# Two-layer transformer on eight cores: in the second attention, the reciprocal of an item's softmax sums is issued before the next item's value and sum matmuls

## The chip, the cores and the metric

The kernel runs on the 8 cores of one Trainium2 chip. Every core computes one of the eight sequences of the batch by itself, with all the weights; the cores exchange nothing. The metric is the device time of the slowest core in microseconds (us). Engines are named as the profile names them: PE (matmuls), PEld (weight loads, which overlap PE), DVE (vector), ACT (scalar), POOL and SP. TensorE's clock has two granted levels, 1.2 GHz (0.50 in the profile's clock column) and 2.4 GHz (1.00).

## What is computed

Each sequence is 2048 tokens of width 1024. Two layers follow each other, each a half-weighted feed-forward block, an attention, and a second half-weighted feed-forward block. The change touches only the attention of the second layer:

```python
q = rope(proj(wq, bq)); k = rope(proj(wk, bk)); v = proj(wv, bv)   # 16 heads of 64
score = jnp.einsum('bhqd,bhkd->bhqk', q, k) / math.sqrt(HEAD_DIM)
score = jnp.where(causal[None, None], score, -jnp.inf)
attn = jax.nn.softmax(score, axis=-1)
out = jnp.einsum('bhqk,bhkd->bhqd', attn, v)
out = out.transpose(0, 2, 1, 3).reshape(B, S, DIM)
return jnp.einsum('bsd,ed->bse', out, wo) + bo
```

## The kernel before

The program is a list of operations in Python's order. Each engine takes its own operations in that order. A helper, `Prog.op`, works out the waits from buffer names: an operation waits for the last writers of what it reads, and for the last writers and all readers of what it writes. Names in one list of `GROUPS` share memory; `take(name)` makes a fresh buffer that inherits the writers and readers of its whole group. Two groups matter here. One is `pb4`, `pb4bank`, `Bp0`, `Bp1`, `sm0`, `sm1`, all in one bank of PSUM. The other is `pb5` with `pb5s0` to `pb5s2`. PE never waits for itself.

The second attention (`emit_attn(1)`) works through 256 items, an item being one tile of 128 queries (`qt`, 0 to 15) and one head (`h`, 0 to 15). Because of the causal mask an item of tile qt has n = qt + 1 blocks of 128 keys. The stages of an item:

- `stageA_sc` (L1262): scores of the first two groups of 512 keys, on PE (L1253), into a quarter of `pbig` each.
- `stageA_exp` (L1270): for items with more than 1024 keys it alternates exponentials (ACT, L1287) and the remaining score matmuls, since a quarter must be read before it is written again. Then the mask is added to the last block (DVE, L1299) and the last exponentials follow. The exponentials go to `P` or `PT` by the item's parity, so they wait for the sum matmuls of two items before.
- `stageB2pv` (L1309), all on PE: n value matmuls (L1334, called pv below) into a third of `pb5`, then n matmuls with a column of ones (L1345, called sm), which sum the exponentials into `sm0` or `sm1`. Each sm matmul writes its `sm` buffer and also `pb4bank`.
- `stageC1` (L1353), on DVE: the reciprocal of the 128 sums, read from `pb4` (L1359, called recip). It reads `sm` and also `pb4bank`.
- `stageC2` (L1365): one fp32 matmul that spreads the reciprocals over 128 partitions (PE, L1376, called ob, in two passes), its copy to `Bq` (DVE, L1382, called be), and the product with the value sums (DVE, L1397, called pve). For the last head of a tile there follow the load of the residual (POOL's queue, L1405), 64 matmuls with the output weights (L1417), eight additions (L1432) and the store (POOL's queue, L1438).

The loop (L1451) staggers the stages. In iteration i it issues, in this order: scores of item i + 2, the rest of the scores, the mask and the exponentials of item i + 1, pv and sm of item i, recip of item i - 1, then ob, be and pve of item i - 2. The reciprocal of item i - 1 therefore stands behind sm of item i, and by the shared `pb4bank` it waits for it, though it reads another item's sums. The ob of item i - 2 takes a buffer of the same group and waits for that reciprocal.

The first attention (`layer == 0`, one head, 16 items) issues the stages of one item one after another.

Of the kernel before, what the change touches and what calls it, by code (L numbers as in the profile page):

```python
# [245 lines left out]
class Builder:  # L246
# [971 lines left out]
    def emit_attn(self, layer):  # L1218
# [17 lines left out]
        def _scores(i, kg, pqs):  # L1236
            qt, h = items[i]
            par = i % 2
            L = (qt + 1) * 128
            qs = slice(qt * 128, qt * 128 + 128)  # L1240
            if layer == 0:
                lq = [(c, 0, 128) for c in range(NCH)]
            else:
                lq = [(h // 2, (h % 2) * 64, 64)]
            n = min(512, L - kg * 512)
            qr = 2 * par + kg % 2
            pqB = self.takeQ(qr)
            pqs[kg] = pqB
            for kc in range(kg * 4, kg * 4 + n // 128):
                col = qr * 512 + (kc % 4) * 128  # L1250
                for j, (c, poff, kw) in enumerate(lq):
                    p.op("T", lambda e, c=c, poff=poff, kw=kw, kc=kc, qs=qs,
                         col=col, j=j, nl=len(lq): e.matmul(  # L1253
                             pbig[:, col:col + 128],
                             sb["k"].ap()[poff:poff + kw, c,
                                          kc * 128:(kc + 1) * 128],
                             sb["q"].ap()[poff:poff + kw, c, qs],
                             start=(j == 0), stop=(j == nl - 1)),
                         reads=[qB, kB], writes=[pqB],
                         tag=f"a{layer}s{qt}_{h}_{kc}")  # L1260

        def stageA_sc(i):  # L1262
            qt, h = items[i]
            kgs = ((qt + 1) * 128 + 511) // 512
            pqs = {}
            for kg in range(min(2, kgs)):
                _scores(i, kg, pqs)
            state[i] = pqs

        def stageA_exp(i):  # L1270
            qt, h = items[i]
            par = i % 2
            L = (qt + 1) * 128
            kgs = (L + 511) // 512
            PTn = "PT" if par == 0 else "P"
            PTap = sb[PTn].ap()
            PTkg = {}
            colB = 16 if layer == 0 else h
            pqs = state[i]

            def _exp(kg):
                n = min(512, L - kg * 512)
                qr = 2 * par + kg % 2
                ptB = self.take(PTn)
                PTkg[kg] = ptB
                p.op("S", lambda e, qr=qr, n=n, kg=kg, colB=colB,
                     PTap=PTap: e.activation(  # L1287
                         PTap[:, kg * 512:kg * 512 + n],
                         pbig[:, qr * 512:qr * 512 + n], AF.Exp,
                         bias=sb["negB"].ap()[:, colB:colB + 1], scale=sc),  # L1290
                     reads=[pqs[kg], self.B("negB")], writes=[ptB],
                     tag=f"a{layer}exp{qt}_{h}_{kg}")

            for kg in range(2, kgs):
                _exp(kg - 2)
                _scores(i, kg, pqs)
            nlast = L - (kgs - 1) * 512
            qrl = 2 * par + (kgs - 1) % 2
            p.op("V", lambda e, qr=qrl, n=nlast: e.tensor_tensor(  # L1299
                pbig[:, qr * 512 + n - 128:qr * 512 + n],  # L1300
                pbig[:, qr * 512 + n - 128:qr * 512 + n],
                sb["maskdiag"].ap(), ALU.add),
                reads=[self.B("maskdiag"), pqs[kgs - 1]],
                writes=[pqs[kgs - 1]], tag=f"a{layer}mask{qt}_{h}")
            for kg in range(max(0, kgs - 2), kgs):
                _exp(kg)
            state[i] = (PTn, PTkg)

        def stageB2pv(i):  # L1309
            qt, h = items[i]  # L1310
            par = i % 2
            L = (qt + 1) * 128
            nkc = L // 128
            PTn, PTkg = state[i]
            PTap = sb[PTn].ap()
            if layer == 0:
                pvB = [self.take("pb5"), self.take("pb6")]
                for m in range(NCH):
                    pv = pb5v if m < 4 else pb6v
                    for kc in range(nkc):  # L1320
                        p.op("T", lambda e, kc=kc, m=m, nkc=nkc, pv=pv,
                             PTap=PTap: e.matmul(
                                 pv[:, m % 4, :],
                                 sb["v_tm"].ap()[:, kc, m * 128:(m + 1) * 128],
                                 PTap[:, kc * 128:(kc + 1) * 128],
                                 start=(kc == 0), stop=(kc == nkc - 1)),
                             reads=[PTkg[kc // 4], vB], writes=[pvB[m // 4]],
                             tag=f"a{layer}pv{qt}_{kc}_{m}")
            else:
                sl = (i % 3) * 128  # L1330
                pvB = self.take(f"pb5s{i % 3}")
                for kc in range(nkc):
                    p.op("T", lambda e, kc=kc, h=h, sl=sl, nkc=nkc,
                         PTap=PTap: e.matmul(  # L1334
                             self.pb[5].ap()[0:64, sl:sl + 128],
                             sb["v_tm"].ap()[:, kc, h * 64:(h + 1) * 64],
                             PTap[:, kc * 128:(kc + 1) * 128],
                             start=(kc == 0), stop=(kc == nkc - 1)),
                         reads=[PTkg[kc // 4], vB], writes=[pvB],
                         tag=f"a{layer}pv{qt}_{h}_{kc}")  # L1340
            smB = self.take(f"sm{par}")
            tkB = self.take("pb4bank")
            for kc in range(nkc):
                p.op("T", lambda e, kc=kc, par=par, nkc=nkc, PTap=PTap:
                     e.matmul(self.pb[4].ap()[0:1, par * 128:par * 128 + 128],  # L1345
                              sb["ones_col"].ap(),
                              PTap[:, kc * 128:(kc + 1) * 128],
                              start=(kc == 0), stop=(kc == nkc - 1)),
                     reads=[PTkg[kc // 4], self.B("c_ones_col")],
                     writes=[smB, tkB], tag=f"a{layer}sm{qt}_{h}_{kc}")  # L1350
            state[i] = (pvB, smB)

        def stageC1(i):  # L1353
            qt, h = items[i]
            par = i % 2
            pvB, smB = state.pop(i)
            srB = self.take("srow")
            rr = sb["srow"].ap()[0:1, par * 128:par * 128 + 128]
            p.op("V", lambda e, rr=rr, par=par: e.reciprocal(  # L1359
                rr, self.pb[4].ap()[0:1, par * 128:par * 128 + 128]),  # L1360
                reads=[smB, self.B("pb4bank")], writes=[srB],
                tag=f"a{layer}ri{qt}_{h}")
            state[i] = (pvB, srB, rr)
# [87 lines left out]
        for i in range(n_it):  # L1451
            if i + 2 < n_it:
                stageA_sc(i + 2)
            if i + 1 < n_it:
                stageA_exp(i + 1)
            stageB2pv(i)
            if layer == 0:
                stageC1(i)
                stageC2(i)
            else:  # L1460
                if i >= 1:
                    stageC1(i - 1)
                if i >= 2:
                    stageC2(i - 2)
        if layer == 1:
            stageC1(n_it - 1)
            stageC2(n_it - 2)
# [270 lines left out]
```

How the kernel before makes its waits and increments, by code:

```python
    def emit(self):  # L117
        nc = self.nc
        rank = {}
        sems = {}
        for stream, seqs in self.needed.items():
            order = sorted(seqs)
            step = 16 if len(stream) > 1 else 1
            rank[stream] = {q: (i + 1) * step for i, q in enumerate(order)}
            sems[stream] = nc.alloc_semaphore(f"sem_{stream}")
        for o in self.ops:
            eng = self.eng[o.eng]
            for (ps, pq) in o.waits:
                eng.wait_ge(sems[ps], rank[ps][pq])
            if o.fn is None:
                continue
            inst = o.fn(eng)
            if o.tag:
                try:
                    inst.annotate(o.tag)
                except Exception:
                    pass
            if o.stream in rank and o.seq in rank[o.stream]:
                step = 16 if len(o.stream) > 1 else 1
                inst.then_inc(sems[o.stream], step)
        return len(self.ops)
```

## Time and profile before

| what | value |
|---|---|
| median of the runs | 7615.74 us (2 runs, 7604.42 and 7627.07) |
| profiled execution: its own time | 7482.6 us |
| its span on the slowest core (core 3) | 7481.3 us (cores 7448.9 to 7481.3) |
| mean granted clock of the cores | 0.686 to 0.689 |
| busy share of the span | PE 53%, PEld 31%, DVE 31%, ACT 23%, POOL 9% |
| chain that ended last, by engine | PE 46%, DVE 16%, issue 14%, DMA 12%, ACT 7% |
| second attention, first to last ob | about 4869 to 6284 us of the span |

The profiled execution is 1.7% shorter than the median of the runs. In the profile a group of instructions is named by its line in the kernel, its engine and what it writes and reads. Numbers behind "idle before" are the time the engine stood still just ahead of it, and what ended that. Start times count from the first instruction on the core.

### The profile page before, as it was taken

To read this page: it belongs to the slowest core of one execution; us is meant where nothing else is said; L and a number is where in the kernel's file an instruction comes from. 1 tells how busy PE (TensorE), PEld (TensorE's weight loads), DVE (VectorE), ACT (ScalarE), POOL (GpSimd) and SP (SyncE) were. 2 spreads that over 40 slices of the span, in tenths; PEclk is the share of its full clock that TensorE was granted. 3 is DMA by queue.
4 is the path that set the end of the run, shared out by engine and by line. 5 is a ranking of instruction groups with operands and counts; after the bars stand their busy time and mean duration, and the time that the engine had idled before them with its cause. 6 is when DMAs were issued, how large, how long until landed. Compare 5 with 4: busy or idle time off the path is not lost.

```text
span 7481.3 us, 92299 instructions; the slowest of 8 cores (7448.9 to 7481.3 us)
## 1 busy us (share of the span) xinstructions
PE 3937.3 (53%) x25748; PEld 2333.6 (31%) x25748; DVE 2297.4 (31%) x4336; ACT 1698.1 (23%) x2621; POOL 698.9 (9%) x996
## 2 busy tenths in 40 slices
PE   1276312355714760777772245345677774377777
PEld 0022100125601220444441022024555664144444
DVE  2444533112214221333331301334333331133333
ACT  1133100120012330222321122101223342123222
POOL 0000000000000000232221000300000000122222
PEclk7598656677857985777776577555556665677777
DMA  3312233211120004000000232000000002000000
GB/s 119 95 51 64 77 108 119 100 62 43 49 87 9 0 1 141 18 15 21 12 18 7 78 107 74 0 12 12 15 15 12 10 10 102 12 18 18 18 18 12
DMA packets 105075, 329.11 MB, mean 44 GB/s; under 512 B 10746, under 2 KB 21115, under 8 KB 99452
## 3 DMA queue, kind: packets, MB, share of 16 engines
q1 hardware_dynamic: 81532, 239.33, 9.9%
q0 software_dynamic: 23040, 83.90, 3.5%
q8 instruction: 216, 3.54, 0.2%
q14 instruction: 287, 2.35, 0.1%
HBM read 247.69 MB, written 75.50 MB: 43 GB/s over the span
## 4 chain that ended last, share of the span: by engine, by line
PE 46%; DVE 16%; issue 14%; DMA 12%; ACT 7%; POOL 3%; POOLq 1%; SPq 1%; DVEq 1%; ACTq 0%
PE pbig L1621 7%; PE pbig L1668 6%; PE pbig L849 5%; PE pb L1334 3%; PE pb L1345 3%; DVE srow L1359 3%; PE pbig L1012 3%; PE pb L1376 2%; PE pbig L864 2%; PE pbig L1253 2%; PE pb L1417 2%; PE pbig L1042 2%; POOLq L129 1%; DMA wprq_d<-tmpb 1%; PE pb L1606 1%
## 5 line engine op out<-in xcount | busy, mean ns | idle before, releaser
L1668 PE MATMUL pbig<-h,wprq 128*128 128x256 bf16 x4096 | 610.0, 295 | 221.0 <-ACT h L1655 219.9
L1668 PEld LDWEIGHTS pbig<-h,wprq 128*128 128x128 bf16 x4096 | 418.2, 102 | 419.8 <-issue 364.4
L493 PE MATMUL pb<-xb,ones_col 128*1 128x512 bf16 x128 | 56.5, 620 | 742.4 <-DVE xb L486 738.8
L849 PE MATMUL pbig<-fb,cn 128*128 128x512 bf16 x1536 | 384.1, 417 | 57.1 <-ACT fb L841 57.1
L1359 DVE RECIPROCAL srow<-pb 1x128 f32<-1x128 f32 x272 | 257.1, 945 | 509.1 <-PE pb L1345 509.1
L1376 PE MATMUL pb<-srow,ones_row_f 1*128 1x128 f32 x544 | 188.7, 443 | 377.8 <-DVE srow L1359 377.1
L1287 ACT ACTIVATE P<-pbig,negB 128x512 bf16<-128x512 f32 (+3 forms) x340 | 212.3, 625 | 722.8 <-DVE pbig L1299 343.2
L1287 ACT ACTIVATE PT<-pbig,negB 128x512 bf16<-128x512 f32 (+3 forms) x340 | 211.5, 622 | 567.9 <-DVE pbig L1299 258.0
L1629 DVE TENSOR_TENSOR sq<-h 128x256 bf16<-128x256 bf16 x512 | 149.8, 293 | 552.2 <-ACT h L1626 535.4
L1621 PE MATMUL pbig<-lnx_d,wfcq 128*128 128x256 bf16 x2048 | 296.4, 288 | 39.2 <-POOL lnx_d L1598 39.2
L1621 PE MATMUL pbig<-lnx_c,wfcq 128*128 128x256 bf16 x2048 | 294.8, 286 | 38.5 <-POOL lnx_c L1598 38.4
L1626 ACT ACTIVATE h<-pbig 128x256 bf16<-128x256 f32 x512 | 195.6, 384 | 446.7 <-PE pbig L1621 444.2
L1253 PE MATMUL pbig<-q,k 64*128 64x128 bf16 (+1 forms) x3264 | 273.2, 258 | 2.9 <-ACT PT L1287 2.8
L493 PEld LDWEIGHTS pb<-xb,ones_col 128*1 128x1 bf16 x128 | 13.9, 115 | 791.5 <-issue 791.5
L1376 PEld LDWEIGHTS pb<-srow,ones_row_f 1*128 1x128 f32 x544 | 122.8, 280 | 441.7 <-issue 441.7
L849 PEld LDWEIGHTS pbig<-fb,cn 128*128 128x128 bf16 x1536 | 160.2, 105 | 278.4 <-issue 130.9
L1012 PE MATMUL pbig<-lnx_half,wslotA 128*128 128x512 bf16 x512 | 119.2, 398 | 218.6 <-ACT wslotA L475 218.6
L1621 PEld LDWEIGHTS pbig<-lnx_d,wfcq 128*128 128x128 bf16 x2048 | 188.7, 102 | 137.7 <-issue 112.9
L864 PE MATMUL pbig<-h1b,cn 128*128 128x512 bf16 x768 | 181.1, 378 | 95.4 <-ACT h2b L870 71.4
L1621 PEld LDWEIGHTS pbig<-lnx_c,wfcq 128*128 128x128 bf16 x2048 | 187.9, 101 | 136.0 <-issue 111.9
L1417 PE MATMUL pb<-outv,wo_t 128*128 128x128 bf16 x2048 | 184.8, 277 | 82.0 <-DVE outv L1389 66.0
L1253 PEld LDWEIGHTS pbig<-q,k 64*128 64x128 bf16 (+1 forms) x3264 | 209.1, 113 | 54.4 <-issue 46.9
(200 smaller groups left out, 6330.4 us busy)
## 6 DMA issues: line engine op xcount, KB each, us to landing
wstage<-wfcT SPq DMA_DIRECT2D x64, 512.0 KB, 4.4
wstage<-wprT SPq DMA_DIRECT2D x64, 512.0 KB, 3.9
wfcq<-wfcq_d SPq DMA_DIRECT2D x2, 8192.0 KB
wprq<-wprq_d SPq DMA_DIRECT2D x2, 8192.0 KB
xtile<-xs_a POOLq DMA_DIRECT2D x16, 1024.0 KB, 6.1
wstage<-cn_w SPq DMA_DIRECT2D x26, 512.0 KB, 4.6
x<-xT SPq DMA_DIRECT2D x1, 8192.0 KB, 29.5
wfcq_d<-tmpb POOLq DMA_DIRECT2D x32, 256.0 KB, 4.5
```

What stands on the lines that cost most here:

```text
L849: p.op("T", lambda e, m=m, c=c, qr=qr: e.matmul(pbig[:, qr * 512:qr * 512 + 512], sb["cn1"].ap()[:, c, m * 128:(m + 1) * 128], fb[:, c, :] ...
L864: p.op("T", lambda e, m=m, c=c: e.matmul(pbig[:, 1024:1536], sb["cn2"].ap()[:, c, m * 128:(m + 1) * 128], h1[:, c, :], start=(c == 0), sto ...
L1012: wap=wap, lh=lh: e.matmul(pbig[:, qr * 512:qr * 512 + 512], wap[:, c, m * 128:(m + 1) * 128], lh[:, c, ng * 512:(ng + 1) * 512], start=(c ...
L1253: col=col, j=j, nl=len(lq): e.matmul(pbig[:, col:col + 128], sb["k"].ap()[poff:poff + kw, c, kc * 128:(kc + 1) * 128], sb["q"].ap()[poff:p ...
L1287: PTap=PTap: e.activation(PTap[:, kg * 512:kg * 512 + n], pbig[:, qr * 512:qr * 512 + n], AF.Exp, bias=sb["negB"].ap()[:, colB:colB + 1], ...
L1334: PTap=PTap: e.matmul(self.pb[5].ap()[0:64, sl:sl + 128], sb["v_tm"].ap()[:, kc, h * 64:(h + 1) * 64], PTap[:, kc * 128:(kc + 1) * 128], s ...
L1345: e.matmul(self.pb[4].ap()[0:1, par * 128:par * 128 + 128], sb["ones_col"].ap(), PTap[:, kc * 128:(kc + 1) * 128], start=(kc == 0), stop=( ...
L1359: p.op("V", lambda e, rr=rr, par=par: e.reciprocal(rr, self.pb[4].ap()[0:1, par * 128:par * 128 + 128]), reads=[smB, self.B("pb4bank")], w ...
L1376: p.op("T", lambda e, rr=rr, bc=bc: e.matmul(self.pb[4].ap()[:, bc:bc + 128], sb["ones_row_f32"].ap(), rr, start=True, stop=True), reads=[ ...
L1417: p.op("T", lambda e, m=m, c=c, pyv=pyv: e.matmul(pyv[:, m % 4, :], sb["wo_t"].ap()[:, c, m * 128:(m + 1) * 128], sb["outv"].ap()[:, c, :] ...
L1621: p.op("T", lambda e, m=m, c=c, ps_=ps_, lnap=lnap: e.matmul(ps_, sb["wfcq"].ap()[:, c, m * 128:(m + 1) * 128], lnap[:, c, :], start=(c == ...
L1668: p.op("T", lambda e, m=m, c=c, ps_=ps_: e.matmul(ps_, sb["wprq"].ap()[:, c, m * 128:(m + 1) * 128], sb["h"].ap()[:, c, :], start=(c == 0) ...
```

## The change

In the loop over items, for the second attention only, `stageC1(i - 1)` is issued before `stageB2pv(i)`, where it stood behind it. No operation is added, removed or resized.

```diff
                 stageA_exp(i + 1)
+            if layer == 1 and i >= 1:
+                stageC1(i - 1)
             stageB2pv(i)
             if layer == 0:
                 stageC1(i)
                 stageC2(i)
-            else:
-                if i >= 1:
-                    stageC1(i - 1)
-                if i >= 2:
-                    stageC2(i - 2)
+            elif i >= 2:
+                stageC2(i - 2)
```

## Rows read from the trace of the kernel before

**Rows 1.** Page, costliest groups: busy us, mean ns, idle before and its releaser

```profile
L1359 DVE RECIPROCAL srow<-pb 1x128 f32<-1x128 f32 x272 | 257.1, 945 | 509.1 <-PE pb L1345 509.1
L1376 PE MATMUL pb<-srow,ones_row_f 1*128 1x128 f32 x544 | 188.7, 443 | 377.8 <-DVE srow L1359 377.1
...
L1376 PEld LDWEIGHTS pb<-srow,ones_row_f 1*128 1x128 f32 x544 | 122.8, 280 | 441.7 <-issue 441.7
```

**Rows 2.** Windows, two stretches: length, busy us (count) per engine, granted clock, DMA

```profile
4866.00:5528.00 662.00, 386.94 (x2670) 274.56 (x2670) 254.74 (x590) 122.97 (x211) 14.23 (x16) 0.54 0.05 14
...
5643.00:6283.00 640.00, 475.83 (x4651) 396.20 (x4648) 202.93 (x460) 239.18 (x367) 10.64 (x12) 0.63 0.06 18
```

**Rows 3.** Timeline, items of n = 8: start, duration, engine, line, idle before

```profile
5450.94 0.76 PE L1376 MATMUL pb<-srow,ones_row_f 1*128 1x128 f32 x2 [1.20 <-DVE srow L1359]
...
5451.88 0.29 DVE L1382 COPY Bq<-pb 128x128 f32<-128x128 f32 x1 [1.08 <-PE pb L1376]
5452.27 0.28 DVE L1397 TENSOR_TENSOR outv<-pb,Bq 64x128 bf16<-64x128 f32 x1
5452.59 0.30 DVE L1299 TENSOR_TENSOR pbig<-pbig,maskdiag 128x128 f32<-128x128 f32 x1
...
5455.87 0.76 PE L1376 MATMUL pb<-srow,ones_row_f 1*128 1x128 f32 x2 [1.20 <-DVE srow L1359]
```

**Rows 4.** Timeline, start of the stage, items of n = 1

```profile
4866.64 0.95 DVE L1359 RECIPROCAL srow<-pb 1x128 f32<-1x128 f32 x1 [0.86 <-PE pb L1345]
...
4867.73 0.27 PE L1345 MATMUL pb<-PT,ones_col 128*1 128x128 bf16 x1 [0.67 <-DVE srow L1359]
...
4872.77 0.76 PE L1376 MATMUL pb<-srow,ones_row_f 1*128 1x128 f32 x2 [1.20 <-DVE srow L1359]
...
4876.21 0.76 PE L1376 MATMUL pb<-srow,ones_row_f 1*128 1x128 f32 x2 [1.20 <-DVE srow L1359]
```

**Rows 5.** Timeline, behind the output matmuls of the first query tile

```profile
4956.19 0.29 DVE L1299 TENSOR_TENSOR pbig<-pbig,maskdiag 128x128 f32<-128x128 f32 x1
4956.39 0.94 DVE L1359 RECIPROCAL srow<-pb 1x128 f32<-1x128 f32 x1
...
4956.88 0.89 POOL L1438 DMA_DIRECT2D xs_a<-xnew  x1 [8.01 <-DVE pbig L1299]
...
4961.10 0.28 DVE L1397 TENSOR_TENSOR outv<-pb,Bq 64x128 bf16<-64x128 f32 x1 [2.46 <-DMA xs_a<-xnew]
4961.30 0.28 DVE L1299 TENSOR_TENSOR pbig<-pbig,maskdiag 128x128 f32<-128x128 f32 x1
```

**Rows 6.** Timeline, items of n = 9

```profile
5519.78 0.76 PE L1376 MATMUL pb<-srow,ones_row_f 1*128 1x128 f32 x2 [1.20 <-DVE srow L1359]
...
5521.65 0.30 DVE L1299 TENSOR_TENSOR pbig<-pbig,maskdiag 128x128 f32<-128x128 f32 x1 [0.25 <-PE pbig L1253]
...
5524.93 0.76 PE L1376 MATMUL pb<-srow,ones_row_f 1*128 1x128 f32 x2 [1.20 <-DVE srow L1359]
```

**Rows 7.** Timeline, items of n = 16, a pass with long matmuls

```profile
6221.49 0.76 PE L1376 MATMUL pb<-srow,ones_row_f 1*128 1x128 f32 x2 [1.20 <-DVE srow L1359]
...
6223.73 0.30 DVE L1299 TENSOR_TENSOR pbig<-pbig,maskdiag 128x128 f32<-128x128 f32 x1 [0.62 <-PE pbig L1253]
...
6225.39 1.86 PE L1345 MATMUL pb<-P,ones_col 128*1 128x128 bf16 x16
...
6228.45 0.76 PE L1376 MATMUL pb<-srow,ones_row_f 1*128 1x128 f32 x2 [1.20 <-DVE srow L1359]
```

**Rows 8.** Timeline, items of n = 16, a pass with short matmuls

```profile
6204.85 0.45 PE L1376 MATMUL pb<-srow,ones_row_f 1*128 1x128 f32 x2 [1.20 <-DVE srow L1359]
...
6207.29 1.05 PE L1345 MATMUL pb<-PT,ones_col 128*1 128x128 bf16 x16
...
6208.44 1.47 ACT L1287 ACTIVATE PT<-pbig,negB 128x512 bf16<-128x512 f32 x2 [0.83 <-PE pb L1345]
...
6209.54 0.45 PE L1376 MATMUL pb<-srow,ones_row_f 1*128 1x128 f32 x2 [1.20 <-DVE srow L1359]
```

## The prediction, as put on record before the changed kernel was run

> **What bounds the kernel now.** I read the page's costliest groups first, because the change touches two lines of one loop and the groups say what PE waits for there. In [rows 1] PE stood idle 377 us in front of ob, nearly all of it until a reciprocal ended, and the reciprocals had stood idle 509 us until an sm ended. So the two lines wait for each other in turn, 272 times, of which 256 are the second attention's and 16 the first's, which the change leaves alone. A reciprocal lasts 0.945 us whatever n is.
>
> Next the timeline, to see where in an item that wait lies. At n = 8 the order on PE is ob, scores, pv, sm, and then 1.20 us of nothing until the next ob [rows 3]. That pause stands in every item, also at n = 1, 9 and 16 [rows 4, 6, 7, 8]. It is sm's end, a reciprocal, and the handover to PE. The sums that ob needs are an item older than the reciprocal it waits for: the wait comes from the shared bank alone.
>
> Last the windows, for the clock. Over the items of n up to 8 (and the first few of 9) the granted clock is 0.54, so close to the 1.2 GHz level; over those of n from 11 (and the later half of 10) it is 0.63, a mix with about 26% of the time at 2.4 GHz [rows 2], as 0.5 + 0.5 x 0.26 = 0.63. Passes at either level stand in [rows 7] (ob takes 0.76 us) and [rows 8] (0.45).
>
> **What the change does to the order.** Nothing is added or removed. stageB2pv issues on PE only and stageC1 on DVE only, so the order on each engine stays as it is: on DVE mask(i+1), recip(i-1), be(i-2), pve(i-2); on PE scores, pv(i), sm(i), ob(i-2). No DMA changes its place in POOL's or SP's queue. Only waits change. Before, recip(i-1) waits for sm(i) and ob(i-2) for recip(i-1). After, recip(i-1) finds as last writer of the bank the ob of item i-3, for which be(i-3) ahead of it on DVE has already waited: it is free as soon as DVE comes to it. In its place sm(i) waits for recip(i-1), since it writes the bank that recip reads. Behind sm(i) on PE stand ob(i-2) and the scores of item i+3, so a late reciprocal still stops PE, one step earlier; ob(i-2) itself then waits for nothing. While recip(i-1) runs, PE has scores and pv(i) to do. That is the cover. Where they are shorter than the DVE chain, the DVE chain sets sm's start.
>
> **Cost for n = 1 to 8.** Before, an item takes 3.44 us at n = 1 [rows 4] and 4.93 at n = 8 [rows 3], so 0.213 us for each block of keys and 3.23 + 0.213n in all. Two groups of n matmuls lie on that path (pv and sm), so one matmul is 0.107 us at this clock. After, the path from ob to the next ob is: to be 0.94, to pve 0.39, to mask 0.32 [rows 3] or 0.20 in the other parity [rows 5], 0.26 on average, to recip 0.20 [rows 5], to sm 1.09 (the one place of before where a reciprocal releases an sm [rows 4]), n matmuls of 0.107, and a handover x from sm to ob on PE, which no row of before shows. Below, x is 0 (matmuls flow back to back). Above, I take 0.24, about one weight load of ob, 0.28 in [rows 1], less a few hundredths that it runs ahead. I take the middle, 0.12. That makes 3.00 + 0.107n. The pv matmuls have dropped out of the path; they run beside mask and recip. The saving is 0.23 + 0.107n: 0.34 us at n = 1, 1.09 at n = 8, and 5.7 us for the eight sizes together.
>
> The row gives no sign that ob's weight load runs early, as it waits with its matmul. The Trainium skill ("TensorE: Matmul & The Clock Gate", Part 2, step 1) says PE pulls weight loads ahead of matmuls in flight, while matmuls stay in order. By that rule x would be near 0 and the whole sum 29 us better (240 items by 0.12); no run here shows it yet, and the sum keeps 0.12.
>
> **Items that save nothing.** Once in a query tile the reciprocal stands on DVE behind the eight additions of the output. There PE stands idle anyway, and after the change sm(n) comes behind the reciprocal and no longer ahead of the stall. In [rows 5] pve comes 4.71 us behind that recip, held by the landing of the store. The new path recip to pve is 1.09 + 0.107n + 0.12 + 0.94 + 0.39, so 4.25 us at n = 16: still under 4.71, no loss but no gain. So I count 15 items of 16: 15 x 5.7 = 85 us for n = 1 to 8.
>
> **Cost for n = 9 to 16.** With over 1024 keys mask(i+1) waits for score matmuls of the same iteration. At n = 9 mask starts 1.87 us behind ob [rows 6]; then 0.20 + 1.09 to sm, 9 x 0.107 and 0.12: 4.24 against 5.15, a saving of 0.91. Mask and sm each move by 0.107 with n, as do both halves of the path before, so I keep 0.91 for n = 9 to 12. At n = 16 and 1.2 GHz mask is 2.24 behind ob, sm could start at 3.53 but PE reaches it only at 3.90 [rows 7]: the reciprocal is fully covered. The item becomes 3.90 + 16 x 0.107 + 0.12 = 5.73 against 6.96, saving 1.23. Between 0.91 and 1.23, n = 13 to 16 get 1.1.
>
> At 2.4 GHz less is left at n = 16, since ACT is then late next. The item takes 4.69 [rows 8]; an sm matmul is half of 0.107, so 16 last about 0.87. After, ob follows sm at once and the two exponentials that wait for sm's end start about 0.15 behind ob and end at 1.6. The last scores wait for the second of them, so mask comes near 2.1, recip at 2.3, sm at 3.4 and the next ob at 4.4 (estimates from these rows): saving 0.3. With 26% of the time at 2.4 GHz, n = 13 to 16 save 0.74 x 1.1 + 0.26 x 0.3 = 0.89. That makes 15 x (4 x 0.91 + 4 x 0.89) = 108 us at the clock of before.
>
> **The clock.** Between n = 1-8 and n = 11-16 PE's busy share in [rows 2] rises from 58% (387 of 662) to 74% (476 of 640), and the granted clock with it from 0.54 to 0.63. After the change the same PE work stands in a shorter stretch. The after-cycle at n = 16 is 5.73 at one level and 4.4 at the other, 1.3 apart; each ten points more of time at 2.4 GHz bring 0.1 x 1.3 x 120 items = 16 us. I take fifteen points, 23 us. The ends are no time at 2.4 GHz (26 points less, minus 41 us) and all (74 points more, plus 115).
>
> **Sum.** 85 + 108 + 23 = 216 us. Against the profiled execution's own 7482.6 (its span is 7481.3, so next to nothing lies around it) that is 7267, 2.9% less. The median of the runs, 7615.7, is 133 us longer than that execution; the saving is of the same items, so I take it off there: 7400 us.
>
> **Rivals.**
> - *The clock rises for the whole of n = 9 to 16.* For it speaks that at n = 16 and 1.2 GHz PE would be almost without a pause, with 5.7 us of cycle all filled by matmuls. Against it: at 2.4 GHz the exponentials open pauses again. Saving 85 + 108 + 115 = 308, so 7308 us. The Trainium skill ("TensorE: Matmul & The Clock Gate", Part 1) says the slow level is the default and activity releases it, which points this way; [rows 2] agree in direction, with no measure of how far.
> - *The clock falls to 1.2 GHz throughout.* The pause of PE moves, and passes at 2.4 GHz in [rows 8] may depend on where it lies. Saving 85 + 108 - 41 = 152, so 7464 us, on the edge of 2%.
> - *The wait takes the place of the one removed.* PE idles before sm(i) as long as it did before ob, wherever scores and pv do not outlast be, pve, mask and recip, so at all n up to 12. Then only n = 13 to 16 gain, 60 x 0.89 = 53 us: 7562 us. Against it: these DVE steps partly ran beside PE's already, and the sums above count them in full.
> - *Slower, at the tile's end.* If the store's landing did not hold pve there, sm(n) would be added to the stall once a tile: 0.107n + 0.12, together 16 us for the 15 later tiles. It decides only if the 240 other items save less than 0.07 us each, far under the smallest worked out (0.34). Then about 7630 us, and over 2% slower is out of its reach unless a stall grows too.
> - *The change does nothing*, because another wait keeps recip behind sm(i). I find none: its inputs are older and DVE's order is the same. 7616 us.
>
> **How the numbers follow.** Chances: the forecast 0.60, clock up 0.15, clock down 0.12, wait moved 0.10, slower 0.02, nothing 0.01. The range is the forecast with its bounds. The good end is all of n = 9 to 16 at 2.4 GHz with some of x gone: 308 + 18 = 326, so 7290. The bad end is none at 2.4 GHz and x at 0.24, 152 - 29 = 123, widened to 106 for part of the moved wait: 7510. Left out are most of the moved wait, slower and nothing, with tails: under 2 in 10. About 2% is what a measurement of this kernel can tell from no change, 152 us here. Faster by more: 0.60 + 0.15 + half of the clock-down case, 0.81. Within 2%: 0.06 + 0.10 + 0.01 = 0.17. Slower: 0.02.
>
> **What would show it.** The reciprocal's idle until sm (509 us in [rows 1]) should be gone but for the 16 items of the first attention and a few; PE's idle before ob should fall from 377 to some 30 us. New idle before sm, released by the reciprocal, should appear, some 0.8 us an item at n = 1 and nothing at n = 13 to 16 at 1.2 GHz, with several us once a tile. Items should take 3.1 us at n = 1, 3.9 at n = 8, 4.2 at n = 9. The windows of n from 9 show the clock. I am wrong if sm's new idle at n = 8 exceeds 1 us, if ob starts over 0.3 us behind sm's last matmul, or if the clock over n = 11 to 16 falls under 0.55.

## The result, and the profile after

The changed kernel takes 7367.9 us (median of 11 runs) against 7591.4 for the kernel before (10 runs), where 7400 us had been forecast. In some executions the cores of one die run at a lower granted clock and the time is longer; every ratio here is taken without those, and as the profiled execution of the changed kernel is one of them, everything below is read on core 5, of its other die, for every kernel alike. So taken the ratio is 0.973, with a 95% interval of 0.966 to 0.979: faster by 2.7%, where 2.9% had been forecast.

The line view of the reciprocal, limited to the second attention, gives the stage's length: count, duration in ns (least, median, most), first and last start; then what DVE waited for ahead of it, and who waited for it (us, times). Before:

```profile
L1359 DVE RECIPROCAL srow<-pb x256: 935/946/947, 4862.6 to 6280.5; 1x128 f32<-1x128 f32 x128
its engine sat idle before it (us, times) until:
  PE pb L1345: 447.7, 240
who waited for it (us, times):
  PE pb L1376: 355.4, 255
```

After, with what DVE waited for ahead of it, and who waited for it, in the same form:

```profile
L1359 DVE RECIPROCAL srow<-pb x256: 934/935/947, 4907.0 to 6107.5; 1x128 f32<-1x128 f32 x128
its engine sat idle before it (us, times) until:
  PE pb L1345: 0.6, 2
who waited for it (us, times):
  PE pb L1345: 185.6, 208
  PE pb L1376: 2.0, 1
```

From first to last reciprocal the stage shrank from 1417.9 to 1200.5 us, by 217 us; 216 had been worked out. On the other seven cores, read in the same way, it shrank by 194 to 221 us. The reciprocal no longer waits for sm (L1345), 0.6 us where it was 447.7. PE no longer waits for it ahead of ob (L1376), 2 us for 355.4. A new wait of PE has come, ahead of sm: 186 us. The whole span of core 5 shrank less, from 7477.0 to 7304.5, since the stage began 44 us later in this execution; nothing in the program differs ahead of it. In the profiles of the kernels below its first reciprocal started anywhere from 4851 to 4934 us.

The windows of the changed kernel, from n = 1 to 8, n = 9 and 10, and n = 11 to 16 (columns as in [rows 2]; the clock is the third number from the end):

```profile
4907.00:5459.00 552.00, 372.86 (x2480) 262.73 (x2480) 238.70 (x566) 115.62 (x198) 12.45 (x14) 0.54 0.05 14
5459.00:5619.00 160.00, 137.70 (x1114) 109.76 (x1112) 61.62 (x144) 57.87 (x96) 3.54 (x4) 0.54 0.05 14
5619.00:6108.00 489.00, 395.69 (x4400) 322.21 (x4399) 183.72 (x428) 224.69 (x344) 10.64 (x12) 0.81 0.06 19
```

The row of before on the same core for n = 11 to 16:

```profile
5679.00:6281.00 602.00, 448.83 (x4380) 375.55 (x4377) 187.55 (x427) 224.18 (x343) 10.65 (x12) 0.63 0.06 18
```

Up to n = 10 the clock stayed near 1.2 GHz, as before. From n = 11 it rose from 0.63 to 0.81, so from 26% to 62% of the time at 2.4 GHz. This 0.81 is a mix: on core 5 the stage holds only 0.50 and 1.00, before and after. But the records of some other cores hold a third granted level, 0.81 throughout a stretch, as here on core 0 of the changed kernel, ahead of the attention:

```profile
764.00:794.00 30.00, 22.99 (x84) 8.17 (x81) 10.39 (x12) 8.24 (x12) 2.17 (x4) 0.81 0.36 105
```

Cores 2 and 3 were granted it for 230 to 245 us of the stage itself; there the mean over n = 11 to 16 is 0.70, on the other six 0.78 to 0.82, and before 0.62 to 0.66 on all eight.

The timeline of the changed kernel. At n = 1, one item from ob to the next ob:

```profile
4925.58 0.79 PE L1376 MATMUL pb<-srow,ones_row_f 1*128 1x128 f32 x2
...
4926.55 0.29 DVE L1382 COPY Bq<-pb 128x128 f32<-128x128 f32 x1 [1.31 <-PE pb L1376]
4926.94 0.28 DVE L1397 TENSOR_TENSOR outv<-pb,Bq 64x128 bf16<-64x128 f32 x1
4927.26 0.30 DVE L1299 TENSOR_TENSOR pbig<-pbig,maskdiag 128x128 f32<-128x128 f32 x1
...
4927.59 0.95 DVE L1359 RECIPROCAL srow<-pb 1x128 f32<-1x128 f32 x1
...
4928.69 0.26 PE L1345 MATMUL pb<-PT,ones_col 128*1 128x128 bf16 x1 [1.03 <-DVE srow L1359]
...
4928.88 0.79 PE L1376 MATMUL pb<-srow,ones_row_f 1*128 1x128 f32 x2
```

At n = 8, 9 and 16:

```profile
5408.09 1.01 PE L1345 MATMUL pb<-PT,ones_col 128*1 128x128 bf16 x8 [0.28 <-DVE srow L1359]
...
5409.03 0.79 PE L1376 MATMUL pb<-srow,ones_row_f 1*128 1x128 f32 x2
...
5412.82 0.79 PE L1376 MATMUL pb<-srow,ones_row_f 1*128 1x128 f32 x2
...
5483.54 0.79 PE L1376 MATMUL pb<-srow,ones_row_f 1*128 1x128 f32 x2
...
5486.73 1.12 PE L1345 MATMUL pb<-P,ones_col 128*1 128x128 bf16 x9 [0.25 <-DVE srow L1359]
...
5487.78 0.79 PE L1376 MATMUL pb<-srow,ones_row_f 1*128 1x128 f32 x2
...
6078.64 0.48 PE L1376 MATMUL pb<-srow,ones_row_f 1*128 1x128 f32 x2
...
6080.42 0.38 PE L1253 MATMUL pbig<-q,k 64*128 64x128 bf16 x4 [0.40 <-ACT P L1287]
...
6080.91 0.30 DVE L1299 TENSOR_TENSOR pbig<-pbig,maskdiag 128x128 f32<-128x128 f32 x1 [0.93 <-PE pbig L1253]
6081.24 0.95 DVE L1359 RECIPROCAL srow<-pb 1x128 f32<-1x128 f32 x1
...
6082.33 1.05 PE L1345 MATMUL pb<-PT,ones_col 128*1 128x128 bf16 x16 [0.52 <-DVE srow L1359]
...
6083.32 0.48 PE L1376 MATMUL pb<-srow,ones_row_f 1*128 1x128 f32 x2
```

The chain of the forecast stands there step by step: ob, be, pve, mask, recip, sm, ob. Items alternate between two lengths by parity (at n = 1 the one shown, 3.30, and 3.05), 3.17 on average where 3.44 stood in [rows 4]. At n = 8 they take 3.92 on average for 4.93 in [rows 3], at n = 9 4.30 for 5.15 in [rows 6].

### The profile page after: what moved, and what is told of

It is laid out like the page before. It is cut to its first block, busy times and chain, and to the rows that moved or that the text cites. A ratio compares the mean times of both kernels' runs of the same rounds, so it can differ in the third digit from the quotient of the medians.

```text
span 7404.9 us, 92045 instructions; the slowest of 8 cores (7282.0 to 7404.9 us)
## 1 busy us (share of the span) xinstructions
PE 4008.4 (54%) x25748; PEld 2324.6 (31%) x25748; DVE 2284.8 (31%) x4336; ACT 1698.1 (23%) x2621; POOL 699.0 (9%) x996
## 4 chain that ended last, share of the span: by engine, by line
PE 45%; DVE 15%; issue 13%; DMA 12%; ACT 8%; POOL 3%; POOLq 1%; SPq 1%; DVEq 1%; ACTq 0%
PE pbig L1620 7%; PE pbig L1667 6%; PE pbig L849 6%; PE pbig L1012 3%; PE pb L1345 3%; PE pbig L864 3%; DVE srow L1359 3%; PE pbig L1253 2%; PE pb L1376 2%; PE pb L1417 2%; PE pbig L1042 2%; DMA wprq_d<-tmpb 2%; POOLq L129 1%; PE pb L1605 1%; DVE tmpa L555 1%
## 5 line engine op out<-in xcount | busy, mean ns | idle before, releaser
L849 PE MATMUL pbig<-fb,cn 128*128 128x512 bf16 x1536 | 419.4, 445 | 56.0 <-ACT fb L841 56.0
L1253 PE MATMUL pbig<-q,k 64*128 64x128 bf16 (+1 forms) x3264 | 297.0, 253 | 21.4 <-ACT P L1287 10.9
L864 PE MATMUL pbig<-h1b,cn 128*128 128x512 bf16 x768 | 202.8, 412 | 95.4 <-ACT h2b L870 71.4
L1382 DVE COPY Bq<-pb 128x128 f32<-128x128 f32 x272 | 79.3, 291 | 498.7 <-PE pb L1376 364.7
L503 ACT ACTIVATE tmpa<-xb 128x512 bf16<-128x512 bf16 x64 | 40.2, 629 | 801.4 <-DVE xb L486 756.8
```

The costliest lines, as they stand in the source:

```text
L849: p.op("T", lambda e, m=m, c=c, qr=qr: e.matmul(pbig[:, qr * 512:qr * 512 + 512], sb["cn1"].ap()[:, c, m * 128:(m + 1) * 128], fb[:, c, :] ...
L864: p.op("T", lambda e, m=m, c=c: e.matmul(pbig[:, 1024:1536], sb["cn2"].ap()[:, c, m * 128:(m + 1) * 128], h1[:, c, :], start=(c == 0), sto ...
L1253: col=col, j=j, nl=len(lq): e.matmul(pbig[:, col:col + 128], sb["k"].ap()[poff:poff + kw, c, kc * 128:(kc + 1) * 128], sb["q"].ap()[poff:p ...
```

## The experiments

Stage lengths are from first to last reciprocal of the second attention on core 5, in the profiled execution of each kernel; the third column has the least and the most over all eight cores. Ratios are of the whole time to the kernel before, with 95% intervals.

| kernel | stage, us | all cores | ratio |
|---|---|---|---|
| before | 1417.9 | 1404.5 to 1419.8 | 1 |
| changed | 1200.5 | 1199.0 to 1212.4 | 0.973 (0.966 to 0.979) |
| a sixteen-element reciprocal | 1048.7 | 1039.7 to 1048.7 | 0.958 (0.952 to 0.964) |
| before, pause filled | 1252.6 | 1251.1 to 1260.3 | 0.974 (0.971 to 0.977) |
| reciprocal ahead of the mask | 1079.8 | 1078.6 to 1093.2 | 0.961 (0.955 to 0.967) |
| before's order, own banks | 1038.2 | 1029.4 to 1042.9 | 0.953 (0.949 to 0.957) |
| changed, filled | 1225.0 | 1199.4 to 1231.1 | 0.974 (0.969 to 0.979) |
| own banks, filled | 1094.6 | 1047.1 to 1094.6 | 0.959 (0.953 to 0.964) |
| own banks, reciprocal first | 1045.2 | 1044.8 to 1051.4 | 0.951 (0.946 to 0.956) |

**Is it the shared bank, or the place in the order?** `e4_own_banks` keeps before's order and takes the wait through the shared bank away by moving buffers.

```diff
+    ["pb6", "sm0x"], ["pb7", "Bp0x", "Bp1x"],
...
-            smB = self.take(f"sm{par}")
-            tkB = self.take("pb4bank")
+            split = layer == 1
+            smB = self.take("sm0x" if split and not par else f"sm{par}")
+            tkB = smB if split else self.take("pb4bank")
+            smp = self.pb[6 if split and not par else 4].ap()
...
-            bqpB = self.take(f"Bp{par}")
...
+            bqpB = self.take(f"Bp{par}x" if split else f"Bp{par}")
+            tkB = bqpB if split else self.take("pb4bank")
+            bpp = self.pb[7 if split else 4].ap()
```

> The kernel before with its order, but in the second attention the sums of even items lie in another bank of PSUM, and the spread reciprocals in a third, so that no reciprocal shares a bank with the next item's sm. Theory, the wait came from the shared bank alone: PE's idle before ob falls under 40 us, sm does not wait for a reciprocal either, items take about 2.3 us at n = 1 and 3.8 at n = 8, and the time is 60 to 110 us below the changed kernel's (about 0.961 of before). Rival, the place of the reciprocal in the order is what counts: time as before.

```profile
L1363 DVE RECIPROCAL srow<-pb x256: 933/935/947, 4933.6 to 5971.8; 1x128 f32<-1x128 f32 x128
its engine sat idle before it (us, times) until:
  PE pb L1348: 0.2, 1
who waited for it (us, times):
```

This is the line view of the reciprocal in that kernel: nobody waits for it any more. From the view of waits, PE's idle ahead of ob (L1383) and ahead of sm (L1348), in total, times and longest:

```profile
PE pb L1348 <- DVE xnew L1439: 40.7, 13, 24.7
PE pb L1383 <- DVE xnew L1439: 15.8, 14, 1.5
PE pb L1383 <- DVE Bq L1389: 1.7, 2, 1.1
```

Ahead of ob that is 17.5 us, under the 40 expected. Nearly all that is left waits at the tiles' ends for the additions of the output (L1439), since the two banks now used, `pb6` and `pb7`, also take the sums of the output matmuls. Items take 2.2 us at n = 1 and 3.7 at n = 8, and the stage is 162 us shorter than the changed kernel's, more than expected. Cores 4 and 5 were granted the third level, 0.81, for about 140 us of the stage here; on the other six it took 1029 to 1035 us. So the bank made the wait; the order is one way round it, and not the better one, since it leaves PE waiting ahead of sm. No run dropped the shared name and left the buffers in one bank, so whether the wait could just be left out is not shown.

**Does the reciprocal set sm's start?** `e1_short_recip` is the changed kernel with

```diff
-            p.op("V", lambda e, rr=rr, par=par: e.reciprocal(
-                rr, self.pb[4].ap()[0:1, par * 128:par * 128 + 128]),
+            nr = 16 if layer == 1 else 128
+            p.op("V", lambda e, par=par, nr=nr: e.reciprocal(
+                sb["srow"].ap()[0:1, par * 128:par * 128 + nr],
+                self.pb[4].ap()[0:1, par * 128:par * 128 + nr]),
```

> The changed kernel, but in the second attention the reciprocal takes only 16 of the 128 sums (the other 112 are left out, so those rows are scaled by old values). Theory, the DVE chain be, pve, mask, recip sets the start of sm wherever scores and pv are shorter: the 186 us that PE idles before sm in the changed kernel fall under 50, and the time falls by 110 to 150 us below the changed kernel's (about 0.955 of before), nearly all at n = 1 to 5 and where the clock is high. Rival, the reciprocal is already covered and something else (the handover between engines) sets sm: under 30 us.

The line view of its reciprocal:

```profile
L1360 DVE RECIPROCAL srow<-pb x256: 233/235/247, 4917.5 to 5966.2; 1x16 f32<-1x16 f32 x128
...
who waited for it (us, times):
...
  PE pb L1345: 81.7, 28
```

The reciprocal fell from 0.935 to 0.235 us and the stage by 152 us. PE's wait ahead of sm fell to 82 us and not under 50. The 15 long waits at the tiles' ends, one of 26.9 us, make 78 of it, so in the plain items next to nothing is left. The theory holds, with one miss: I had not counted the tile ends. In the whole time the ratio is 0.958, for about 0.955 expected. The gain of the stage is more than the wait saved (104 us); the clock rose further here too, to 0.91 over n = 11 to 16.

**Is the mask in the chain?** `e3_recip_first`:

```diff
+            if layer == 1 and i >= 1:
+                stageC1(i - 1)
             if i + 1 < n_it:
                 stageA_exp(i + 1)
-            if layer == 1 and i >= 1:
-                stageC1(i - 1)
             stageB2pv(i)
```

> The changed kernel with the reciprocal moved one step further, ahead of the mask and exponentials of item i+1, so that DVE does recip, then mask. Theory, mask stands in the chain that ends in sm: items of n = 1 to 8 lose 0.26 us each (120 items, 31 us), at n = 9 and 10 0.3 us, and where the clock is high 0.4 us; 50 to 80 us below the changed kernel, about 0.963 of before. Rival, exponentials that now come later hold pv: no gain, or a loss of up to 0.3 us an item (70 us).

Items fell from 3.17 to 2.90 us at n = 1, 3.92 to 3.70 at n = 8 and 4.30 to 3.91 at n = 9, near what was expected (0.26, 0.26 and 0.3 us less), and nothing was lost by later exponentials. The stage fell 121 us, over the 50 to 80 expected: over n = 11 to 16 the clock rose from 0.81 to 0.93. In the whole time the ratio is 0.961, for about 0.963 expected.

**With own banks, does the place matter?** `f3_banks_recip_first` is e3's order on e4's banks.

> The kernel with own banks, with the reciprocal ahead of the mask on DVE as well. Theory, once no sm waits for a reciprocal, its place on DVE is worth nothing more: within 15 us of the own-banks kernel (about 0.953 of before). Rival, mask and exponentials come later and hold pv: 30 us or more longer.

1045.2 against 1038.2 us on core 5, and 1044.8 to 1051.4 against 1029.4 to 1035.0 on cores without the third level: the place is worth nothing once no sm waits for a reciprocal, and if anything costs some 15 us. At 0.951 this and own banks alone (0.953) are the fastest kernels found here, about 2% below the changed one.

**How much is the clock?** `e2_fill_before` leaves the wait and before's order and puts idle work in PE's pause, in all items but those of the third head of a tile.

```diff
+        def fill():
+            fB = self.take("pb7")
+            for _ in range(10):
+                p.op("T", lambda e: e.matmul(
+                    self.pb[7].ap()[0:1, 0:128], sb["ones_col"].ap(),
+                    sb["ident"].ap(), start=True, stop=True),
...
             else:
+                if items[i][1] != 2:
+                    fill()
                 if i >= 1:
                     stageC1(i - 1)
```

> The kernel before, order unchanged, with ten extra 128-column matmuls (1.07 us at 1.2 GHz) put in PE's pause between sm and ob of the second attention; they write a bank that nobody reads there. It separates the clock from the wait. Theory, part of the gain at n of 11 and more is the clock, which rises because PE's pauses are gone: with the pause filled the granted clock over n = 11 to 16 goes from 0.63 to 0.75 or more and the time falls 40 to 90 us below before, with the wait still there. Rival, the clock rose for another reason: clock as before and time within 15 us of before.

Its windows over n = 11 to 16, and an item of n = 16 on its timeline (L1449 is the fill):

```profile
5618.00:6104.00 486.00, 368.04 (x5272) 316.04 (x5269) 186.28 (x426) 224.10 (x343) 10.64 (x12) 0.93 0.07 22
```

```profile
6052.39 1.05 PE L1345 MATMUL pb<-P,ones_col 128*1 128x128 bf16 x16
...
6053.28 0.72 PE L1449 MATMUL pb<-ident,ones_col 128*1 128x128 bf16 x10
...
6053.56 0.95 DVE L1359 RECIPROCAL srow<-pb 1x128 f32<-1x128 f32 x1 [1.91 <-PE pb L1345]
...
6054.65 0.46 PE L1376 MATMUL pb<-srow,ones_row_f 1*128 1x128 f32 x2 [0.64 <-DVE srow L1359]
```

The wait is still there, ob follows the reciprocal as before, and yet the stage is 165 us shorter and the kernel as fast as the changed one. That is more than the 40 to 90 us expected. The clock over n = 11 to 16 rose to 0.93 and the items of n = 16 take 4.69 us, the length of before's pass at 2.4 GHz in [rows 8]. Up to n = 6 the clock and the items stayed as before.

So the two ways to the same total must be kept apart, by size of item (from the first reciprocal of a group to that of the next; us):

| items | before | changed | before, filled | changed, filled |
|---|---|---|---|---|
| n = 1 to 8 | 633.0 | 552.1 | 611.8 | 559.9 |
| n = 9, 10 | 183.8 | 160.3 | 155.2 | 184.3 |
| n = 11, 12 | 191.2 | 145.4 | 156.7 | 154.2 |
| n = 13 to 16 | 409.9 | 342.7 | 329.0 | 326.6 |

**What is the wait worth at the high clock?** The last column is `f1_fill_after`, the changed kernel with

```diff
+            if layer == 1:
+                qf = 2 * (i % 2)
+                fB = self.takeQ(qf)
+                for _ in range(8):
+                    p.op("T", lambda e, qf=qf: e.matmul(
+                        pbig[0:1, qf * 512:qf * 512 + 128],
+                        sb["ones_col"].ap(), sb["ident"].ap(),
...
             for kg in range(min(2, kgs)):
                 _scores(i, kg, pqs)
```

> The changed kernel with eight extra 128-column matmuls ahead of the scores of each item (into columns that the scores then overwrite). It asks what the removed wait is worth once the clock is high in both, against the kernel before with its pause filled (1253 us from the first to the last reciprocal on core 5, items of 4.69 us at n = 16 and 4.13 at n = 11). Theory, the clock is the larger part of the gain at n of 13 and more, the wait the larger part at n up to 12: granted clock 0.9 or more over n = 11 to 16, items of 4.5 to 4.7 us at n = 16 and 3.4 to 3.6 at n = 11, and the time within 40 us of the changed kernel's either way at n = 9 to 16; at n up to 6 the extra matmuls cost 0 to 0.4 us an item if the clock stays low. Rival, the wait is worth its full 1.1 us at either clock: items of 3.6 us at n = 16.

Its windows over n = 9 and 10, and n = 11 to 16:

```profile
5461.00:5645.00 184.00, 162.19 (x1371) 129.06 (x1368) 61.73 (x144) 57.94 (x96) 3.54 (x4) 0.55 0.05 13
5645.00:6126.00 481.00, 387.46 (x5137) 317.19 (x5135) 183.10 (x426) 225.48 (x345) 10.64 (x12) 0.90 0.07 19
```

With the clock high in both, n = 13 to 16 take 329.0 us with the wait and 326.6 with it moved (on all cores 328.5 to 332.8 and 322.3 to 326.6): there the reordering by itself is worth next to nothing, 2 us on core 5 and at most about 10 between any two cores. Items of n = 16 take 4.61 us (4.5 to 4.7 expected; the rival's 3.6 is out), as in the changed kernel at that clock, so the extra matmuls cost nothing there. At n = 11 they take 3.84, over the 3.4 to 3.6 expected, since the extra matmuls lie on the path there; the changed kernel without them takes 3.49 at that clock, against 4.13 with the wait and the fill, so 0.64 is the wait's. At n = 9 and 10 I missed: the clock stayed at 0.55, and the extra matmuls cost 0.95 us an item. On core 4 of the same execution it rose to 0.90 at n = 10, and the tile took 72 us for 93 on core 5. So one and the same program got either clock. The window of that tile on core 4:

```profile
5538.40:5610.30 71.90, 55.54 (x716) 45.07 (x714) 30.93 (x73) 29.77 (x48) 1.77 (x2) 0.90 0.06 16
```

`f2_banks_fill` put the same eight matmuls ahead of the scores in the own-banks kernel, for n up to 10.

> The kernel with sums and spread reciprocals in their own banks, with eight extra 128-column matmuls ahead of the scores of each item of n up to 10. There, at n = 8 and 9, PE had almost no pause and yet a granted clock of 0.55. If the clock rises by the extra matmuls as it did in the kernel before with its pause filled: items of about 2.7 us at n = 8 against 3.7, and 60 to 100 us less over the stage. If it stays at 1.2 GHz: 0.3 to 0.85 us more an item at n = 5 to 10, 30 to 60 us longer.

On core 5 the clock rose within n = 9 (items then take 2.6 to 2.9 us instead of 3.9) but not at n up to 8, where the extra matmuls cost up to 0.9 us an item, and the stage is 56 us longer than without them. Core 5 is the slowest here: on six of the other seven cores the clock rose already at n = 7 or 8, on three of them at n = 7 alone, and fell back to 0.57 or less at n = 8. Their stages are 14 to 51 us longer. The window of n = 8 on core 7, where core 5 took 84 us at 0.56:

```profile
5338.90:5398.40 59.50, 52.91 (x629) 42.55 (x629) 30.25 (x74) 23.49 (x35) 1.77 (x2) 0.84 0.07 20
```

So the second outcome came for n up to 6 on every core, and for n = 7 and 8 on some. On no core did the stage get shorter.

## Why the prediction was right, point by point

- **The order and the waits.** Right as worked out from the names: recip waits for nothing, ob for nothing, and sm of item i for recip of item i - 1.
- **n = 1 to 8.** 85 us forecast, 81 measured. An item takes 3.17 us at n = 1 (3.11 forecast) and 3.92 at n = 8 (3.86). The handover from sm to ob was 0.08 us (4928.69 to 4928.88 is 0.19, less one matmul of 0.107), and ob to be took 0.97 where 0.94 had been read, together 0.11 for the 0.12 taken. What was missed is mask to recip: 0.33 us in one parity, as in the rows of n = 1, and 0.20 in the other, where I had taken 0.20 for both; that is the 0.06.
- **The weight load of ob.** By the rule of the Trainium skill ("TensorE: Matmul & The Clock Gate", Part 2, step 1) on loads pulled ahead, x would have been near 0 and the sum 29 us better. The trace doesn't show that here: the load starts together with its matmul, 0.94 us behind the first of eight sm matmuls of 0.107 (rows of n = 8, and the load's own row):

```profile
5409.03 0.50 PEld L1376 LDWEIGHTS pb<-srow,ones_row_f 1*128 1x128 f32 x2 [0.22 <-issue]
```

  The Trainium skill asks there for row groups that do not conflict, or for a load into the background weight buffer; whether either was given no run shows.
- **n = 9 and 10.** 4.24 forecast at n = 9, 4.30 measured, by the same 0.06.
- **The tile ends.** One item of 16 saves nothing, as forecast: the store's landing still holds pve. At n = 16 it does so by 0.27 us only:

```profile
6041.28 0.94 DVE L1359 RECIPROCAL srow<-pb 1x128 f32<-1x128 f32 x1
...
6045.62 0.28 DVE L1397 TENSOR_TENSOR outv<-pb,Bq 64x128 bf16<-64x128 f32 x1 [0.27 <-DMA xs_a<-xnew]
```

  That is 4.34 us from recip to pve, with 4.25 forecast for the path without the landing. The slower rival was that close at this size, though its price was only 16 us.
- **n = 13 to 16 at 2.4 GHz.** This term was mis-sized: 0.3 us an item forecast, about 0.1 measured (4.61 for 4.69). The step was sound, as the last scores do wait for exponentials (0.40 us in the row at 6080.42) and mask is late by it. But mask came 2.27 us behind ob and not 2.1, and recip 0.33 behind mask.
- **The clock.** Mis-sized the other way. I took 15 points more time at 2.4 GHz; there came 36 at n = 11 to 16 and none at n = 9 and 10. By the after-cycle's own spread at n = 11 (4.58 and 3.49 us), 1.1 us an item, 36 points over 96 items are some 38 us (an estimate), where 23 stood. So the reordering itself gave about 180 us at the clocks of before (193 forecast), and the clock the rest. With the clock counted first, the items of before lie further apart (5.57 and 4.13 us at n = 11, 6.96 and 4.69 at n = 16, 1.86 apart in the middle); then the 36 points are about 64 us and the reordering about 153 (estimates). The split depends on which is counted first.
- **The total.** The forecast sum and the stage's saving agree within 2 us because the low term and the high term cancelled, and not because each was known so well. The choice of core 5 helped too: on the others the saving was 194 to 221 us.
- **The rivals.** That the wait takes the place of the one removed is true in part: 186 us, of which 86 are at the tile ends. There 66 of the 355 us before had stood ahead of ob. At n = 16 and 2.4 GHz it is nearly the whole truth, with 0.4 to 0.5 us ahead of sm in place of 1.20 ahead of ob, and the cycle only 0.08 us shorter. That the clock rises throughout did not happen; that it falls did not either.

The Trainium skill ("TensorE: Matmul & The Clock Gate", Part 1) says that activity releases the slow level. The windows agree at n = 11 to 16, where the change took out pauses and the clock rose, as it did when the pauses were filled instead. At n = 9 and 10 they do not: in the changed kernel with extra matmuls PE was busy 162 of 184 us on core 5, and 0.55 was granted. Why is not settled by these runs.

## What to carry to other kernels

A wait between two engines that handle different items is worth a look at the buffer names: here one name for a whole bank ordered a reader behind the next item's writer, and own banks gave 4.7% where reordering gave 2.7%. When such a wait is moved, write out the chain that now ends at the new waiter; all its steps but the handover from sm to ob were in the trace of before, and gave the saving at n = 1 to 8 within 4 us. Where TensorE's clock is mixed, price each step at both levels, and fill the pause in the old kernel with idle matmuls once, to learn how much of a gain is the clock.

## What was not expected of the hardware

- Ten idle matmuls in 15 items of 16, with the wait left in, made the kernel 2.6% faster: over n = 11 to 16 the granted clock went from 0.63 to 0.93.
- A nearly unbroken PE did not always get the high clock. In the own-banks kernel at n = 8 it was busy 63 of 70 us at a granted 0.55, while the filled kernel of before, with a pause of 0.64 us in every item of n = 11 and more, had 0.93. Under one program the cores differed too (0.90 and 0.55 at n = 10 in the changed kernel with extra matmuls). The row of the own-banks kernel:

```profile
5343.00:5413.00 70.00, 63.19 (x489) 49.59 (x488) 30.25 (x74) 23.50 (x35) 1.77 (x2) 0.55 0.06 16
```

- A reciprocal of one row costs by its length: 0.935 us for 128 numbers, 0.235 for 16 (`e1_short_recip`), so about 6 ns a number and 0.13 us besides, as estimated from these two.
